# Output weights loaded and split in the projection alone, its first two token tiles sharing the row blocks

## What was changed

The scan phase no longer loads or splits any of W_out, and its weights and inputs have tiles of their own. The output projection loads and splits all 16 row blocks. Its first token tile takes blocks 0 to 7 as they come; then the second tile takes them, and from block 8 on both tiles take each block as it comes, into two PSUM buffers. The second tile's y and gate are loaded after block 6 and split after block 7. From the third tile on the order is as before. Cut to its core:

```diff
--- before.py
+++ after.py
@@ scan phase: storage, step schedule @@
-        w = early[:, 0:4 * WU].rearrange("p (s e n) -> p s e n", s=2, e=2)
+        w = m.sb("w", [P, 2, 2, WU], F32R)
-        xln = early[:, 4 * WU:].rearrange("p (t e k n) -> p t e k n", t=TT, e=2, k=KH)
-        wo_hl = early[:].rearrange("p (e k h) -> p e k h", e=2, k=EARLY)
+        xln = m.sb("xln", [P, TT, 2, KH, P], F32R)
...
-        wo = taps[:].rearrange("p s k n -> p (s k n)")
...
-                def split_wo(s, k):
-
-                    return k if s == 1 and not ahead else None
...
-                        step(s, PAIRS * b + i, lead(PAIRS * b + i, ahead), b, nxt=True, wo_k=split_wo(s, i))
+                        step(s, PAIRS * b + i, lead(PAIRS * b + i, ahead), b, nxt=True)
@@ scan phase: sync, GpSimd, ScalarE @@
-            def load_wo(k):
-
-                sp.wait_ge(g_mm, DT * BATCH)
-                sp.wait_ge(wlo_ok, 2 * DT + k)
-                sp.dma_start(wo, io["wo"][:, bass.ds(k, 1), :].rearrange("p o h -> p (o h)")).then_inc(wf_ld[0], 16)
...
-                    if not ahead:
-                        load_wo(i)
...
-            def low_wo(k):
-                pool.wait_ge(whi_ok, 2 * DT + k + 1)
-                pool.tensor_tensor(wo_hl[:, 1, bass.ds(k, 1), :].rearrange("p o h -> p (o h)"), wo,
-                                   wo_hl[:, 0, bass.ds(k, 1), :].rearrange("p o h -> p (o h)"),
-                                   ALU.subtract).then_inc(wlo_ok, 1)
...
-                if wo_k is not None:
-                    low_wo(wo_k)
...
-            def high_wo(k):
-                act.wait_ge(wf_ld[0], 16 * (PAIRS + k + 1))
-                nc.scalar.copy(wo_hl[:, 0, bass.ds(k, 1), :].rearrange("p o h -> p (o h)"), wo).then_inc(whi_ok, 1)
@@ output projection @@
-        wo_late = m.sb("wo_late", [P, 2, DT - EARLY, H], F32R)
-        wo_early = early[:].rearrange("p (e k h) -> p e k h", e=2, k=EARLY)
+        wo_hl = m.sb("wo_hl", [P, 2, DT, H], F32R)
...
+        SECOND = DT // 2
+
+        def first(b):
+            return isinstance(b, int) and b == 0
...
             def tile(b, t, more):
-                if more(t + 1):
+                if more(t + 1) and not (t == 0 and first(b)):
                     load(b, t + 1)
                 sp.wait_ge(h1_ok, TT * b + t + 2)
                 sp.dma_start(h0[:], one(scr["h0"], TT * b + t)).then_inc(h0_ld, 16)
 
             load(0, 0)
-            for k in range(EARLY, DT):
-                if k >= EARLY + 2:
+            for k in range(DT):
+                if k >= 2:
                     sp.wait_ge(wlo_ok, k - 1)
                 sp.dma_start(wo[:, k % 2], io["wo"][:, k, :]).then_inc(wo_ld[k % 2], 16)
-            run_tiles(sp, tile)
+                if k == SECOND - 2:
+                    load(0, 1)
+            for t in range(TT):
+                tile(0, t, lambda v: True)
+            with sp.Fori(1, BATCH - 1) as b:
+                for t in range(TT):
+                    tile(b, t, lambda v: True)
+            for t in range(TT):
+                tile(BATCH - 1, t, lambda v: v < TT)
...
         def _(pe):
             pe.sem_inc(o_mm, 2)
-            with pe.Fori(0, BATCH) as b:
+
+            def row_block(s, k):
+                for c in range(HC):
+                    for n_, (a, e) in enumerate(((0, 0), (1, 0), (0, 1))):
+                        mm = pe.matmul(p_o[s][:, 512 * c:512 * c + 512], ys[s][:, a, k, :],
+                                       wo_hl[:, e, k, 512 * c:512 * c + 512],
+                                       start=(k == 0 and n_ == 0), stop=(k == DT - 1 and n_ == 2))
+                if k == DT - 1:
+                    mm.then_inc(o_mm, 1)
+
+            def tile(b, t):
+                i = TT * b + t
+                pe.wait_ge(lo_ok, i + 3)
+                pe.wait_ge(h1_ok, i + 1)
+                for k in range(DT):
+                    row_block(t % 2, k)
+
+            pe.wait_ge(lo_ok, 3)
+            for k in range(SECOND):
+                pe.wait_ge(wlo_ok, k + 1)
+                row_block(0, k)
+            pe.wait_ge(lo_ok, 4)
+            for k in range(SECOND):
+                row_block(1, k)
+            for k in range(SECOND, DT):
+                pe.wait_ge(wlo_ok, k + 1)
+                for s in range(2):
+                    row_block(s, k)
+            for t in range(2, TT):
+                tile(0, t)
+            with pe.Fori(1, BATCH) as b:
                 for t in range(TT):
...
+                    tile(b, t)
...
                     if t < TT - 1:
-                        high(i + 1, b, t + 1)
+                        if not (t == 0 and first(b)):
+                            high(i + 1, b, t + 1)
...
             high(0, 0, 0)
-            for k in range(EARLY, DT):
-                act.wait_ge(wo_ld[k % 2], 16 * ((k - EARLY) // 2 + 1))
-                nc.scalar.copy(wo_hl(0, k), wo[:, k % 2]).then_inc(whi_ok, 1)
-            with act.Fori(0, BATCH - 1) as b:
+            for k in range(DT):
+                act.wait_ge(wo_ld[k % 2], 16 * (k // 2 + 1))
+                nc.scalar.copy(wo_hl[:, 0, k, :], wo[:, k % 2]).then_inc(whi_ok, 1)
+                if k == SECOND - 1:
+                    high(1, 0, 1)
+            tiles(0)
+            with act.Fori(1, BATCH - 1) as b:
                 tiles(b)
             tiles(BATCH - 1, last=True)
...
-            dve.sem_inc(wlo_ok, EARLY)
...
-                        low(i + 1, b, t + 1)
+                        if not (t == 0 and first(b)):
+                            low(i + 1, b, t + 1)
...
             low(0, 0, 0)
-            for k in range(EARLY, DT):
-                dve.wait_ge(whi_ok, k - EARLY + 1)
-                dve.tensor_tensor(wo_hl(1, k), wo[:, k % 2], wo_hl(0, k), ALU.subtract).then_inc(wlo_ok, 1)
-            with dve.Fori(0, BATCH - 1) as b:
+            for k in range(DT):
+                dve.wait_ge(whi_ok, k + 1)
+                dve.tensor_tensor(wo_hl[:, 1, k, :], wo[:, k % 2], wo_hl[:, 0, k, :], ALU.subtract).then_inc(wlo_ok, 1)
+                if k == SECOND - 1:
+                    low(1, 0, 1)
+            tiles(0)
+            with dve.Fori(1, BATCH - 1) as b:
                 tiles(b)
             tiles(BATCH - 1, last=True)
```

More of the change, by code:

```diff
@@ L35 @@
 PAR = N + 1
-EARLY = DT // 2
 D_SKIP = N
@@ L331, in _, with mamba_phase @@
             run_tiles(dve, tile)
-def mamba_phase(nc, io, scr, early):
+def mamba_phase(nc, io, scr):
     PAIRS = DT // 2
@@ L465, in lead @@
                     return pair + LEAD if more else None
-                def split_wo(s, k):
-                    return k if s == 1 and not ahead else None
                 with eng.Fori(0, PAIRS - 2) as i:
                     for s in range(2):
-                        step(s, PAIRS * b + i, lead(PAIRS * b + i, ahead), b, nxt=True, wo_k=split_wo(s, i))
+                        step(s, PAIRS * b + i, lead(PAIRS * b + i, ahead), b, nxt=True)
                 pair = PAIRS * b + PAIRS - 2
                 step(0, pair, lead(pair, ahead), b, nxt=True)
-                step(1, pair, lead(pair, ahead), b, nxt=True, last_x=ahead, wo_k=split_wo(1, PAIRS - 2))
+                step(1, pair, lead(pair, ahead), b, nxt=True, last_x=ahead)
                 step(0, pair + 1, lead(pair + 1, ahead_last), b, nxt=True, norm=ahead)
-                step(1, pair + 1, lead(pair + 1, ahead_last), b, nxt=ahead, close=True, wo_k=split_wo(1, PAIRS - 1))
+                step(1, pair + 1, lead(pair + 1, ahead_last), b, nxt=ahead, close=True)
             for b in range(BATCH):
@@ L644, in sequence @@
                         step(s, pair, pair + LEAD if ahead else None, 2 * i + 4 + s, 2 * i + 2 + s)
-                if not ahead:
-                    load_wo(PAIRS - 2)
                 pair = PAIRS * b + PAIRS - 2
@@ L654, in sequence @@
                 more = pair + LEAD if ahead_last else None
-                if not ahead:
-                    load_wo(PAIRS - 1)
                 if ahead:
@@ L711, in make_du, with step @@
                 pool.tensor_tensor(du[:, s], delta[:, s], u[:, s], ALU.mult).then_inc(du_ok, 1)
-            def low_wo(k):
-                pool.wait_ge(whi_ok, 2 * DT + k + 1)
-                pool.tensor_tensor(wo_hl[:, 1, bass.ds(k, 1), :].rearrange("p o h -> p (o h)"), wo,
-                                   wo_hl[:, 0, bass.ds(k, 1), :].rearrange("p o h -> p (o h)"),
-                                   ALU.subtract).then_inc(wlo_ok, 1)
-            def step(s, ps, pi, b, nxt=False, close=False, last_x=False, norm=False, ahead=False, split=False, wo_k=None):
+            def step(s, ps, pi, b, nxt=False, close=False, last_x=False, norm=False, ahead=False, split=False):
                 if ps is None:
@@ L1035, in step @@
                     exps(q, s, 7)
-                if wo_k is not None:
-                    high_wo(wo_k)
                 if nxt:
@@ L1173, in _, with out_phase @@
             schedule(dve, step, between, start)
-def out_phase(nc, io, scr, early, stats):
```

(17 more changed lines are left out.)

## What the kernel has to compute

```python
def _layernorm(h): ...                       # over the last axis, no weights
h = orig_W[x] + where(x in ids, delta_table[idx], 0)            # token rows, low-rank correction
h = h + mamba(_layernorm(h))
h = h + experts(_layernorm(h))                                  # top 16 of 64, rank 8

def mamba(hidden):                           # H = 1024, D = 2048, N = 16, L = 512, 8 sequences
    u, gate = split(hidden @ W_in.T)
    u = silu(conv1d(u, 4 taps) + conv_b)
    dt, Bm, Cm = split(u @ Wx.T); each through rmsnorm
    delta = softplus(dt @ Wdt.T + dt_bias)
    state_t = exp(delta_t * A) * state_(t-1) + (delta_t * u_t) * Bm_t
    y_t = sum_n state_t[n] * Cm_t[n]
    y = (y + u * D_param) * silu(gate)
    return y @ W_out.T
```

## Baseline

| | |
|---|---|
| time, median of three | 5049.29 us |
| the profiled execution: its time / its span | 5047.32 us / 5045.5 us |
| busy of the span: PE, DVE, POOL, ACT | 91%, 80%, 64%, 53% |

### Profiler output for the unedited kernel

One profiled execution on the slowest core, in us unless ns is written; L12 is line 12 of the kernel. 1 busy time (PEld: TensorE's weight loads), 2 busy tenths in 40 slices (PEclk: granted clock), 3 DMA queues, 4 the chain that ended last, 5 costly groups with the idle time before them and its releaser, 6 DMA issues. The chain is left out here.

```text
span 5045.5 us, 70953 instructions
## 1 busy us (share of the span) xinstructions
PE 4588.9 (91%) x22884; PEld 3571.0 (71%) x22884; DVE 4025.2 (80%) x3208; ACT 2670.2 (53%) x4795; POOL 3209.3 (64%) x1452
## 2 busy tenths in 40 slices
PE   8798999999999999999999999985555999998999
PEld 4476777777777677777777777764444888887998
DVE  7643999999999999999999999999996333334554
ACT  1243776777677677767777767775554111111111
POOL 1002998999899899999989989999995000000000
PEclk9998999999999999999999999996677999998999
DMA  8997344543633633553363363332113545552221
GB/s 290 348 334 287 140 140 159 195 140 140 217 137 140 238 121 136 179 197 132 136 232 140 140 214 140 140 110 92 33 31 89 159 141 141 150 150 89 83 79 71
DMA packets 387237, 785.58 MB, mean 156 GB/s; under 512 B 57649, under 2 KB 207953, under 8 KB 347634
## 3 DMA queue, kind: packets, MB, share of 16 engines
q1 hardware_dynamic: 377906, 750.60, 43.0%
q0 software_dynamic: 4608, 16.78, 1.2%
q10 hardware_dynamic: 4608, 16.78, 0.8%
HBM read 564.36 MB, written 219.69 MB: 155 GB/s over the span
## 5 line engine op out<-in xcount | busy, mean ns | idle before, releaser
L697 POOL TENSOR_TENSOR ssm_db<-ssm_du,ssm_b_all 128x1024 f32<-128x1024 f32 x1024 | 2408.5, 2385 | 52.0 <-POOL ssm_du L711 19.3
L1103 DVE TENSOR_TENSOR_SCAN ssm_da<-ssm_da,ssm_db 128x1024 f32<-128x1024 f32 x768 | 1753.4, 2283 | 46.2 <-ACT ssm_da L910 32.4
L753 PE MATMUL ssm_p_in<-early 128*128 128x512 f32 x5712 | 1447.9, 406 | 49.0 <-DMA early<-xln_scratch 27.1
L910 ACT ACTIVATE ssm_da<-ssm_delta,ssm_par 128x511 f32<-128x511 f32 x2048 | 1328.1, 680 | 0.0
L753 PEld LDWEIGHTS ssm_p_in<-early 128*128 128x128 f32 x5712 | 1066.5, 190 | 323.6 <-issue 76.9
L772 PE MATMUL ssm_p_y<-ssm_ident,ssm_h 128*128 128x128 f32 x8192 | 1098.0, 287 | 202.3 <-POOL ssm_h L704 176.4
L772 PEld LDWEIGHTS ssm_p_y<-ssm_ident,ssm_h 128*128 128x128 f32 x8192 | 991.7, 149 | 370.3 <-POOL ssm_h L704 232.4
L1113 DVE TENSOR_TENSOR ssm_h<-ssm_da,ssm_c_all 128x1024 f32<-128x1024 f32 x768 | 940.4, 1225 | 61.5 <-PE ssm_p_y L772 36.0
L704 POOL TENSOR_TENSOR ssm_h<-ssm_h,ssm_c_all 128x1024 f32<-128x1024 f32 x256 | 605.6, 2366 | 177.0 <-DVE ssm_h L1103 177.0
L1103 DVE TENSOR_TENSOR_SCAN ssm_h<-ssm_da,ssm_db 128x1024 f32<-128x1024 f32 x256 | 583.2, 2278 | 2.4 <-ACT ssm_da L910 2.4
L908 ACT COPY ssm_da<-ssm_reset 128x2 f32<-128x2 f32 x1024 | 168.0, 164 | 656.2 <-DVE ssm_h L1113 509.9
(11 more groups left out here) (140 smaller groups left out, 3739.0 us busy)
## 6 DMA issues: line engine op xcount, KB each, us to landing
early<-w_scratch SPq DMA_DIRECT2D x112, 2048.0 KB, 8.1
xln_scratch<-emb_xhl SPq DMA_DIRECT2D x32, 1024.0 KB, 4.9
early<-xln_scratch SPq DMA_DIRECT2D x64, 512.0 KB, 6.9
w_scratch<-early SPq DMA_DIRECT2D x16, 2048.0 KB
u_scratch<-ssm_u_new SPq DMA_DIRECT2D x128, 256.0 KB, 3.3
g_scratch<-ssm_g_new SPq DMA_DIRECT2D x128, 256.0 KB, 3.6
ssm_u<-u_scratch SPq DMA_DIRECT2D x128, 256.0 KB, 3.0
ssm_b_all<-bc_scratch SPq DMA_DIRECT2D x64, 512.0 KB, 8.0
```

The costliest lines, as they stand in the source:

```text
L697: pool.tensor_tensor(db[:, j % DR], du[:, s:s + 1, :].to_broadcast([P, G, L]), b_all[:, G * j:G * j + G, :], ALU.mult).then_inc(db_ok, 1)
L753: mm = pe.matmul(bank[:].rearrange("p (t n) -> p t n", t=TT), w[:, s, a, at:at + P], xln[:, :, c, k, :], start=(k == 0 and n_ == 0), stop= ...
L910: a = nc.scalar.activation(da[:, j % 2, n_, 1:L], delta[:, s, 1:L], ACT.Exp, scale=par[:, s, G * j + n_:G * j + n_ + 1])
L1103: dve.tensor_tensor_scan(at.rearrange("p n l -> p (n l)"), da[:, j % 2].rearrange("p n l -> p (n l)"), db[:, j % DR].rearrange("p n l -> p ...
```

## A guess before measuring

VectorE was taken to pace the last sequence's scan, GpSimd close behind. The third projection tile's +21 us less 8 us saved in the scan made +13 us; predicted 5061 us, range 5052 to 5070, slower by over 0.2%: 0.62.

## Timing with the edit

The edit cost 0.65% of the run time.

The changed kernel takes 5084.65 us (median of five, 5073.39 to 5088.35) against 5049.29 us (median of five runs in the same comparison): ratio 1.0065, 95% interval 1.005 to 1.0079. That is slower, as forecast, but about 35 us instead of 12, and outside the range. The profiled execution took 5082.65 us, its span 5080.9 us, which is 35.4 us over the span before.

A forecast was written before the change was run, and what follows sets the result against it.

The forecast's parts named there:

- The second tile's end, +11 us: Output projection: second tile starts again at about 3914, then half a tile and eight blocks for two tiles: 3949.1, before 3937.9.
- The third tile, +21 us, by its split left bare: Output projection: first tile's buffer frees 1.4 us before the second tile ends; 10.7 us lie bare, start near 3959, not 3937.9.
- Later tiles keep their pace: Output projection: tiles after the third run as fast as before, adding nothing to the sum.
- The scan gives 8 us back: Last sequence's scan: without GpSimd's eight subtractions (18.7 us), most of VectorE's 11.5 us idle before its product with C goes.
- the forecast's strongest rival: Last sequence: GpSimd, not VectorE, limits; all 18.7 us return, 5052 us; no own chance, within 0.2% was given 0.33.

## Review

### Why the prediction was right in its direction, and wrong in one mechanism and in its size

**The main cause** of the slowdown is what was forecast: half of the output weights used to be loaded and split under the last sequence's scan, where this cost nothing (that sequence took 396.2 us with it and 399.5 without), and now all of them stand at the start of the output projection. From the projection's first load to the third token tile's sum (VectorE's addition of a finished tile, with which the next split can begin) it takes 121.7 us instead of 97.4, +24.2 of the 35.4 us between the two profiled executions. With the first tile taking all 16 row blocks alone and the second after it, so with nothing shared, it still takes 118.8 us, +21.4; with both sharing the blocks but the first tile eight blocks ahead it takes 110.8, +13.4.

**The second tile's end, +11 us.** The forecast put its start where it was, since its input y still was split only behind the eighth row block, and after that half a tile and eight blocks for two tiles. It started 52.0 us after the projection's first load (51.7 before) and ended 87.9 us after it (75.5 before), 12.4 later. Right.

**The third tile, +21 us, by its split left bare.** The forecast said that the first tile now ends just before the second, so that the third tile's split, which needs the first tile's buffer, no longer hides. Counted from the first load the third tile started 21.6 us later than before, after 8.98 us in which TensorE waited for that split. With the same matmuls in another order, the first tile finishing 12.2 us ahead, the gap was gone and the third sum came at 110.8 us instead of 121.7. Right, and shown.

**"Later tiles keep their pace".** True from the fourth tile on (21.76 us from sum to sum), but not of the third. After the 8.98 us of idle time TensorE was granted 0.83 of its clock over the next 20 us, where it had 1.00 before the change, and from the third tile's start to its sum it took 24.8 us instead of 22.1. This term of 2.7 us was missing; the gap was priced as idle time alone.

**The scan gives 8 us back.** This step failed, in its mechanism. The forecast read VectorE's idle time ahead of its product with C as GpSimd's lateness handed on by TensorE, so that eight subtractions fewer on GpSimd would shorten the last sequence. The row that it read shows VectorE waiting for TensorE (8.7 us); that GpSimd is the reason was inferred. From its first delta to its last (VectorE's sums that give the scan tiles their deltas) the sequence went from 396.2 to 399.5 us instead. What VectorE waits for there is TensorE at its lower clock: no in-projection runs beside this sequence, and TensorE is granted 0.66 to 0.68 of its 2.4 GHz on average, changing between its two levels, 1.2 and 2.4 GHz. The sequence before it has 0.99, and there, past the first two steps, VectorE waits for nothing (25.74 us from one delta to the next). With 48 matmuls per tile added whose result nobody reads, the clock was 0.94, the matmuls that sum the products took 282 ns on average instead of 340, the wait fell from 13.5 to 2.8 us and the sequence to 390.0 us, though TensorE waited for GpSimd's products as long as before (50.8 us against 52.1).

With the eight subtractions put back, on data that nobody reads, the sequence took 397.1 us in one trace, so they cost nothing, and with that the forecast's strongest rival falls too, that GpSimd limits the sequence and all 18.7 us of them come back. In three traces with the subtractions the sequence took 396.2 to 397.1 us at a clock of 0.68 to 0.70, with 10.2 to 10.9 us of that wait in 380 us; in four without them and without added matmuls it took 399.4 to 399.8 at 0.66 to 0.67, with 13.5 to 13.8. The wait moves as the sequence does; how GpSimd's subtractions come with a higher clock was not taken apart.

The Trainium skill's page "TensorE: Matmul & The Clock Gate", in its part 1 on the clock gate, says that the throttled state is the default and that activity releases it. This case agrees: 0.94 with the added matmuls, 0.66 without.

**Storage as a term: it was not in the sum.** The forecast had no term for the new tiles of the scan phase's weights and inputs. With them the normed inputs, which TensorE streams through the in-projection's weights, begin 96 bytes past a multiple of 128 instead of on one, and each in-projection matmul's median went from 389 to 396 ns; the first delta, which stands behind the first in-projection with nothing to hide it, came 4.8 us later. With 32 bytes of padding on either side of the inputs it was 389 ns again and 4.0 us came back. In the kernel before the change, the same inputs moved by 32 bytes cost 5.5 us up to the same mark. Between the first delta and the last sequence the placement may cost more, but there the traces scatter by more than 10 us (2976.3 to 2989.5 us for the stretch), and what it costs there stays open.

The sum as measured in the traces: +24.2 in the projection, +4.8 for the placement, +4.5 in the last sequence and its end, +2.6 in a stretch that scatters by more, -0.7 behind, 35.4 us; forecast were +21 and -8. (That sum of +13 gives 5062 us, 1 over the 5061 that was forecast.) Of the 22 us between forecast and measurement 12.5 lie in the last sequence and its end, where 8 were to be saved and 4.5 were lost, 4.8 in the placement, and some 3 in the projection, 2.7 of them the third tile's lower clock; the rest is in the stretch that scatters.

### What to carry to other kernels

Before counting a relief on one busy engine as time, look at the clock of the engine that the waiting one waits for: a stretch with little matmul work can be bound by TensorE at its lower clock though TensorE is half idle, and a neighbouring stretch of the same loop with more matmuls can show it. When two tiles share operands as they arrive, let the first finish early: interleaved to the end they also free their buffers together, and the next tile's preparation lies bare. After a change of allocations compare the durations of untouched instructions first; a moved tile is a change too.

### What the runs showed of the hardware that was not expected

More matmuls made a stretch shorter: with 100 us of additional TensorE work in 380 us the granted clock was 0.94 instead of 0.66, and the sequence took 390.0 us instead of 399.5.

In these kernels the pace of a matmul went with where its two operands begin, by 32 bytes. One operand is loaded into TensorE (the weights in the in-projection, y in the output projection) and the other is streamed through it (the normed inputs, the row blocks of W_out). The matmul was fast (median 389 ns) where both begin at the same place within 128 bytes: differences of 0 in the in-projection of the kernel before and with 32 bytes of padding around the inputs, and 0 between the eight row blocks that the projection loads itself and y when both had moved by 64. It was slow where they differ: 396 ns at 96, 394 to 396 at 32, and 394 at 64, between the eight blocks loaded in the scan phase, which had not moved, and y, which had. Back to back this is 227 against 233 ns (11.06 and 11.36 us for 48). That it is the difference and not each address, and that 128 is the step, fits these cases and was not tested by itself. The Trainium skill's page "SBUF — State Buffer", under operand start alignment, says that an operand must start at a multiple of its element size; all of these do, and the pace differs all the same.
